# Scales of the weights by broadcast loads alone, in a 4-bit look-up projection with adapters, on one core

**Profile.** How to read it: one execution, slowest core, us unless ns; L and a number is a source line. 1 busy time by engine, 2 the same in 40 slices (tenths; PEclk the granted TensorE clock), 3 DMA queues, 4 the chain that set the end, 5 groups by cost and what they waited for, 6 DMA issues and landing times.

```text
span 91.4 us, 1905 instructions
## 1 busy us (share of the span) xinstructions
PE 78.2 (86%) x779; PEld 37.0 (41%) x779; DVE 76.2 (83%) x131; ACT 58.8 (64%) x48; POOL 4.6 (5%) x11
## 2 busy tenths in 40 slices
PE   5990699795999999999999499999999799998400
PEld 2330697123354444444444244342544355464100
DVE  0064999999999999999969699999999989595850
ACT  0000858279992995637079999999999999901000
POOL 1000139200000000000000000000000000000000
PEclk9999579999999999999999999999999999999975
DMA  0659999999999999999500002808392561947695
GB/s 7 86 224 345 246 428 419 419 423 416 423 423 409 427 427 258 197 229 226 122 4 0 0 11 113 346 0 335 124 396 70 210 249 72 380 183 290 276 402 240
DMA packets 5400, 22.52 MB, mean 246 GB/s; under 512 B 1072, under 2 KB 1328, under 8 KB 3984
## 3 DMA queue, kind: packets, MB, share of 16 engines
q1 hardware_dynamic: 4800, 22.22, 66.9%
q10 hardware_dynamic: 592, 0.18, 0.9%
HBM read 14.01 MB, written 8.39 MB: 245 GB/s over the span
## 4 chain that ended last, share of the span: by engine, by line
PE 57%; DVE 17%; ACT 11%; DMA 6%; issue 3%; ACTq 2%; DVEq 1%
PE ps L514 20%; PE ps L538 12%; PE ps L574 10%; ACT match L266 9%; PE ps L559 8%; DMA ids_sb<-ids 6%; DVE match L400 5%; PE ps L532 5%; DVE x_sb L429 4%; PE ps L551 2%; DVE code L379 2%; ACTq L216 1%; ACT scale_sb L276 1%; DVEq L110 1%; ACTq L284 1%
## 5 line engine op out<-in xcount | busy, mean ns | idle before, releaser
L514 PE MATMUL ps<-match,table 128*32 128x512 bf16 x512 | 31.5, 380 | 3.0 <-ACT match L266 2.3
L266 ACT ACTIVATE match<-code,value,nvalue 128x2048 bf16<-128x2048 uint16 x15 | 31.4, 2094 | 1.7 <-DVE code L379 1.7
L400 DVE TENSOR_SCALAR match<-code,value 128x2048 bf16<-128x2048 uint16 x41 | 30.7, 803 | 0.4
L514 PEld LDWEIGHTS ps<-match,table 128*32 128x32 f16 x512 | 12.6, 96 | 24.4 <-issue 6.4
L429 DVE TENSOR_TENSOR x_sb<-ps,x_sb 128x1024 f32<-128x1024 f32 x16 | 18.8, 1218 | 2.9 <-PE ps L574 2.8
L266 ACT ACTIVATE match<-code,ntop,value 128x2048 bf16<-128x2048 uint16 x8 | 16.8, 2096 | 0.0
L538 PE MATMUL ps<-w_sb,asel 128*128 128x256 f32 x48 | 13.6, 405 | 0.0
L574 PE MATMUL ps<-bxs,m_sb 32*128 32x512 f32 x64 | 10.3, 640 | 0.4 <-ACT m_sb L282 0.4
L538 PEld LDWEIGHTS ps<-w_sb,asel 128*128 128x128 f32 x48 | 8.1, 189 | 5.7 <-issue 4.7
L379 DVE TENSOR_SCALAR code<-words 128x1024 uint16<-128x1024 uint16 x24 | 8.6, 421 | 0.1
L559 PE MATMUL ps<-x_sb,bsel 128*32 128x512 f32 x64 | 8.1, 601 | 0.0
(11 more groups left out here) (51 smaller groups left out, 36.1 us busy)
## 6 DMA issues: line engine op xcount, KB each, us to landing
x_sb<-xT SPq DMA_DIRECT2D x8, 1024.0 KB, 18.1
outT<-x_sb SPq DMA_DIRECT2D x16, 512.0 KB, 2.8
scale_late<-scales SPq DMA_DIRECT2D x4, 512.0 KB, 29.4
words<-packed SPq DMA_DIRECT2D x1, 1024.0 KB, 18.1
words<-packed SPq DMA_DIRECT2D x1, 768.0 KB, 7.8
an_sb<-A SPq DMA_DIRECT2D x1, 512.0 KB, 3.9
bn_sb<-B SPq DMA_DIRECT2D x1, 512.0 KB, 7.2
words<-packed SPq DMA_DIRECT2D x1, 256.0 KB, 5.7
```

Source lines behind the costliest of these rows:

```text
L266: nc.scalar.activation(match[:, slot, j].rearrange("p n q o -> p (n q o)"), code[:, par, half_of].rearrange("p n q u o -> p (n q u o)"), A ...
L400: nc.vector.tensor_scalar(match[:, step % SLOTS_OF_MATCHES, j].rearrange("p n q o -> p (n q o)"), code[:, par, half_of].rearrange("p n q u ...
L514: last = nc.tensor.matmul(ps[t * KK:(t + 1) * KK, W_BANK[slot], :], table[:, j, k, :], columns, start=(j == ORDER[0] and k == 0), stop=(j ...
```

**Starting point.**

| | us |
|---|---|
| median of 3 runs | 92.95 (92.54 to 93.2) |
| the profiled execution's own time | 93.21 |
| its span in the profile | 91.4 |
| busy: TensorE (PE) / VectorE (DVE) / ScalarE (ACT) / GpSimd (POOL) | 78.2 / 76.2 / 58.8 / 4.6 |

**Reference program.**

```python
def _L0_cond_ref(x, A, B, adapter_ids):          # x (8, 256, 1024) f32, A (8, 1024, 16), B (8, 16, 1024)
    B_sel, A_sel = B[adapter_ids], A[adapter_ids]
    Bx = jnp.einsum('bni,bri->bnr', x, B_sel)
    return jnp.einsum('bnr,bor->bno', Bx, A_sel)     # * SCALING, which is 1

def _dequant(weight_packed, centroids, scales):  # (1024, 512) uint8, (16,), (1024, 16)
    hi = (weight_packed >> 4).astype(jnp.int32)
    lo = (weight_packed & 15).astype(jnp.int32)
    idx = jnp.stack([hi, lo], axis=-1).reshape(O, -1)
    return centroids[idx] * jnp.repeat(scales, 64, axis=1)

W = _dequant(weight_packed, centroids, scales)
x = x + jnp.einsum('bsk,ok->bso', cond(x), W)        # f32
```

**Modification.** All 16 steps' scales come as broadcast loads, in five pieces, each as a load for partitions 0 to 63 on SyncE's queue and one for partitions 64 to 127 on ScalarE's. The spreading by TensorE, the splitting into parts on ScalarE and GpSimd, the copies out of PSUM and three idle matmuls ahead of the first look-up are gone. One load of centroids, the ids and the adapter constants are issued by GpSimd. ScalarE makes the last compare of step 0, which VectorE made before; ScalarE's copies of `bxs` and of `m_sb` stand two steps later in its order, and Bx is added in other steps. A Relu of one column stands early on ScalarE. Declarations are left out of the diff.

```diff
...
 REDUCED = (0, 1, 14, 15)
 LOW, HIGH = 0, CPG - 1
-LOW_ON_ACT = [s for s in range(1, STEPS)]
+LOW_ON_ACT = [s for s in range(STEPS)]
 HIGH_ON_ACT = [s for s in range(STEPS // 2, STEPS)]
-BX_AT = {1: (0,), 2: (1,), 3: (2,), 4: (3, 4), 5: (5, 6), 6: (7,)}
+BX_AT = {1: (0, 1), 2: (2,), 3: (3,), 4: (4,), 5: (5,), 6: (6, 7)}
 SLOTS_OF_MATCHES = 3
 CATCH_UP = 3
...
 SPLIT = (QTS - 1) * ST
 OH = OQ // 2
-SPREAD = 2 * ST
+SCALE_PIECES = [(0, 2), (2, 4), (4, 8), (8, 12), (12, STEPS)]
+LATE_SCALES_AT = {3: 3, 5: 4}
 Y_AT = {8: (0,), 9: (1,), 10: (2,), 11: (3,), 13: (4,), 14: (5,), 15: (6,)}
 WARM_UP = 16
-KEEP_WARM = 3
 XP = 3
 STACKED = QTS - 1
-SR = 2 * STEPS
 SLOTS = P // RANK
 SLOT_PARTS = [(kx, km) for kx in range(XP) for km in range(XP)][:SLOTS]
...
-        scale_sb = sb("scale_sb", [P, 2, SUB * OQ], F32)
+        scale_sb = sb("scale_sb", [P, STEPS, SUB * OQ], F32)
...
             queue.dma_start(words[:, u0:u1, :], packed[:, u0:u1, :].unsqueeze(1)
                             .broadcast_to([KK, GROUPS, u1 - u0, WORDS])).then_inc(s_pk[piece], 16)
-        def load_centroids(queue, groups):
+        def load_centroids(queue, groups, done):
             place = lambda c: c // CPG * KK * CPG + c % CPG
             for g in groups:
                 low, high = place(2 * g), place(14 - 2 * g)
                 queue.dma_start(cent_sb[g:P:GROUPS, :].rearrange("p (h l) -> p h l", l=2),
-                                bass.AP(cent.tensor, low, [[CPG, KK], [high - low, 2], [1, 2]])).then_inc(s_cent, 16)
-        def load_scales(queue, parts):
-            for k in parts:
-                queue.dma_start(scale_f32[k * SR:(k + 1) * SR, :], scales.rearrange("q s n -> (q s) n")).then_inc(s_sc, 16)
-        def load_late_scales(queue, qt):
-            for q in range(2):
-                queue.dma_start(scale_late[q * P // 2:(q + 1) * P // 2, qt * ST - SPREAD:(qt + 1) * ST - SPREAD, :],
-                                scales[q, qt * ST:(qt + 1) * ST, :].partition_broadcast(P // 2)).then_inc(
-                                    s_late[qt - SPREAD // ST], 16)
+                                bass.AP(cent.tensor, low, [[CPG, KK], [high - low, 2], [1, 2]])).then_inc(done, 16)
+        def load_scales(queue, piece, q):
+            u0, u1 = SCALE_PIECES[piece]
+            queue.dma_start(scale_sb[q * P // 2:(q + 1) * P // 2, u0:u1, :],
+                            scales[q, u0:u1, :].partition_broadcast(P // 2)).then_inc(s_sc[piece], 16)
         @block.sync
         def _(sp):
             def load_x(c):
                 sp.dma_start(x_sb[:, c, :], xT[c * P:(c + 1) * P, :]).then_inc(s_x[c], 16)
-            load_centroids(sp, (0, 1))
+            load_centroids(sp, (0, 1), s_cent)
             sp.dma_start(an_sb[:, :], A).then_inc(s_a, 16)
             load_words(sp, 0)
             sp.dma_start(bn_sb[:, :], Bn).then_inc(s_b, 16)
-            load_scales(sp, (0, 1, 2))
+            load_scales(sp, 0, 0)
             load_words(sp, 1)
-            for c in range(4):
+            load_scales(sp, 1, 0)
+            for c in range(3):
+                load_x(c)
+            load_scales(sp, 2, 0)
+            for c in range(3, 5):
                 load_x(c)
             load_words(sp, 2)
-            for c in range(4, CH):
+            for c in range(5, CH):
                 load_x(c)
-            load_late_scales(sp, 2)
-            load_late_scales(sp, 3)
+            load_scales(sp, 3, 0)
+            load_scales(sp, 4, 0)
             y_out = outT.rearrange("(c q) t -> q c t", q=P)
             for i in range(2 * CH):
                 c, n = i // 2, i % 2 * HALF
...
                                      code[:, par, half_of].rearrange("p n q u o -> p (n q u o)"), ACT.Relu,
                                      bias=plus, scale=times).then_inc(s_act_match, 1)
-            def copy_scales(step):
-                if step >= SPREAD:
-                    return
-                act.wait_ge(s_sps, step + 1)
-                if step >= 2:
-                    act.wait_ge(s_w, step - 1)
-                nc.scalar.activation(scale_sb[:, step % 2, :], ps[:, Y_BANK + step % 2, :], ACT.Copy).then_inc(s_scp, 1)
             def copy_m(qt, first=0, last=OQ, steps=ST):
                 act.wait_ge(s_m, ST * qt + steps)
                 if qt >= 2:
...
                 nc.scalar.activation(m_sb[:, qt % 2, first:last], ps[:, M_BANK, first:last], ACT.Copy).then_inc(s_mc, 1)
             act.dma_start(con[:, 0:C_ADAPTER], consts[:, 0:C_ADAPTER].rearrange("(g k) n -> k g n", g=GROUPS)).then_inc(s_con, 16)
-            load_centroids(act, (2, 3))
-            act.dma_start(ids_sb[:, :], ids.partition_broadcast(P)).then_inc(s_ids, 16)
-            act.dma_start(con[:, C_ADAPTER:NCONST], consts[:, C_ADAPTER:NCONST]).then_inc(s_sides, 16)
-            mid = slice(SR, 2 * SR)
-            act.wait_ge(s_sides, 16)
-            act.wait_ge(s_own, 1)
-            for q in range(2):
-                nc.scalar.activation(pick_row[:, :, q, :], con[:, C_RANK:C_RANK + SPREAD].unsqueeze(2)
-                                     .broadcast_to([P, SPREAD, P // 2]), ACT.Copy, scale=own[:, q:q + 1]).then_inc(s_pick, 1)
-            act.wait_ge(s_sc, 16 * XP)
-            nc.scalar.activation(scale_parts[:, :], scale_f32[:, :], ACT.Copy).then_inc(s_first, 1)
-            act.wait_ge(s_split, 1)
-            nc.scalar.activation(scale_mid[:, :], scale_left[:, :], ACT.Copy).then_inc(s_mid, 1)
-            act.wait_ge(s_mid, 1)
-            nc.scalar.activation(scale_parts[mid, :], scale_mid[mid, :], ACT.Copy).then_inc(s_parts, 1)
+            load_centroids(act, (2,), s_cent)
+            load_scales(act, 0, 1)
+            load_scales(act, 1, 1)
+            act.wait_ge(s_zeros, 1)
+            nc.scalar.activation(early[:, :], zeros[:, 0:1], ACT.Relu)
+            load_scales(act, 2, 1)
             act.wait_ge(s_ag, 1)
             nc.scalar.activation(asel[:, :, :].rearrange("p c n -> p (c n)"),
...
                                  scale=1.0 - REDUCED[HIGH]).then_inc(s_nvalue, 1)
             act.wait_ge(s_nvalue, 2)
             for step in range(STEPS):
-                if step:
-                    copy_scales(step - 1)
+                if step in LATE_SCALES_AT:
+                    load_scales(act, LATE_SCALES_AT[step], 1)
                 if on_act(step, HIGH):
                     compare(step, HIGH)
+                if step == max(BX_AT) + SLOTS_OF_MATCHES:
+                    act.wait_ge(s_own, 1)
+                    act.wait_ge(s_bx, 1)
+                    for b in range(BPG):
+                        nc.scalar.activation(bxs[:, b * SEQ:(b + 1) * SEQ], ps[:, BX_BANK, b * SEQ:(b + 1) * SEQ],
+                                             ACT.Copy, scale=own[:, b:b + 1]).then_inc(s_bxs, 1)
+                if step % ST == SLOTS_OF_MATCHES and step > ST:
+                    copy_m(step // ST - 1)
                 if on_act(step, LOW):
                     compare(step, LOW)
                 if step == 1:
...
                     nc.scalar.activation(bsel[:, :, :].rearrange("p c n -> p (c n)"),
                                          ps[:, Y_BANK + 2:Y_BANK + 4, :].rearrange("p b n -> p (b n)"),
                                          ACT.Copy).then_inc(s_bsel, 1)
-                if step == max(BX_AT) + 1:
-                    act.wait_ge(s_own, 1)
-                    act.wait_ge(s_bx, 1)
-                    for b in range(BPG):
-                        nc.scalar.activation(bxs[:, b * SEQ:(b + 1) * SEQ], ps[:, BX_BANK, b * SEQ:(b + 1) * SEQ],
-                                             ACT.Copy, scale=own[:, b:b + 1]).then_inc(s_bxs, 1)
-                if step % ST == 1 and step > ST:
-                    copy_m(step // ST - 1)
             copy_m(QTS - 1, 0, OH, ST // 2)
             copy_m(QTS - 1, OH, OQ)
         @block.gpsimd
         def _(pool):
             nc.gpsimd.memset(zeros[:, :], 0.0).then_inc(s_zeros, 1)
+            load_centroids(pool, (3,), s_cent_last)
+            pool.dma_start(ids_sb[:, :], ids.partition_broadcast(P)).then_inc(s_ids, 16)
+            pool.dma_start(con[:, C_ADAPTER:NCONST], consts[:, C_ADAPTER:NCONST]).then_inc(s_sides, 16)
             pool.wait_ge(s_con, 16)
             nc.gpsimd.tensor_scalar(mask[:, :], con[:, C_CODE:C_CODE + 1], 2 * EACH / CPG, None,
...
             pool.wait_ge(s_osum, 1)
             nc.gpsimd.tensor_tensor(own[:, :], own_sums[:, 0, :], own_sums[:, 1, :], ALU.add).then_inc(s_own, 1)
-            last = slice(2 * SR, XP * SR)
-            pool.wait_ge(s_sc, 16 * XP)
-            pool.wait_ge(s_first, 1)
-            nc.gpsimd.tensor_tensor(scale_left[:, :], scale_f32[:, :], scale_parts[:, :], ALU.subtract).then_inc(s_split, 1)
-            pool.wait_ge(s_split, 1)
             pool.wait_ge(s_chosen, 1)
             nc.gpsimd.tensor_tensor(table[:, :, :, :],
                                     con[:, C_DELTA:C_DELTA + KK].unsqueeze(1).unsqueeze(1).broadcast_to([P, CPG, PARTS, KK]),
```

(42 more changed lines are left out.)

**Effect.** Slower: a run takes 14.5% more time than it did.

The changed kernel takes 106.62 us (median of 4 runs, 105.7 to 107.32) against 92.91 us (92.54 to 93.2): a ratio of 1.145, 95% interval 1.135 to 1.154. It is 13.7 us slower; the forecast was 89.0 us, 87.0 to 91.8. The profiled execution took 107.32 us, its span is 105.5 us.

The account below looks back on a forecast made before the run. The prediction took VectorE to set the pace around the change: 92.95 - 2.7 (first compares) - 0.9 (ids) - 1.3 (ScalarE ahead at step 8) + 1.0 (load traffic) = 89.05, so 89.0 us; 87.0 to 91.8 in 8 of 10 cases.

Parts of the forecast that it names:

- Late x, charged 1.0 us: Load traffic: about 2 MB more moves, the last chunk of x comes 4 to 9 us later, costing 1.0 us.
- Two queues for the two halves: Scale loads keep the low rate; TensorE waits over 5 us in steps 1 to 6; about 94.5 us; slower 0.06.
- With the Bx and M copies later, ScalarE enters step 8 ahead: Into step 8: ScalarE, without copies of scales and with later Bx and M copies, recovers 1.3 of VectorE's 1.9 us idle.
- First compares, 2.7 us gained: VectorE's start: six compares at 0.71 us, 4.3 us, instead of seven in 6.98 us beside GpSimd's work; gain 2.7 us.
- Ids, half of 1.78 us: Ahead of the first compares: ids on GpSimd's queue come sooner, saving half of VectorE's 1.78 us wait, 0.9 us.
- The sum without the loads: Whole kernel: 92.95 us less gains of 2.7, 0.9 and 1.3 us, leaving out the 1.0 us charged for load traffic.

**Why the prediction was wrong.**

The kernel got 13.7 us slower, 92.91 to 106.62 us, for two reasons. The larger is that the scales are loaded into 64 partitions at a time: with the same bytes loaded over all 128 partitions it took 98.1 us, about 8 us less, and with the second reason out of the way the difference was 9.2 us (100.6 against 91.3 us). The second is that ScalarE's copies of M moved two steps later: with them alone put back it took 100.6 us, about 6 us less. With both out it took 91.3 us, 1.6 us faster than before the change.

- **Late x, charged 1.0 us: the step that failed, by its size.** The prediction saw that half-partition loads ran at about 210 GB/s at a full DMA share and that x would come 4 to 9 us later than "its 35 us", and then charged 1 us. Two things were mis-sized. The last chunk of x had landed at 39.0 us before, not at 35. And the change puts 3 MB of half loads ahead of the last chunk or beside it, not the 2 MB of added bytes: at 210 GB/s these need 15 us. It landed at 55.0 us, 16 us later than before, and TensorE waited 10.5 us in all for x. Full-span loads of the same bytes brought the landing to 44.9 us, 10 us earlier, where the step from 210 to 420 GB/s is worth 7.5 us for 3 MB. The rest fits the lowest stretch, 50 to 55 us, with 154 GB/s at a DMA share of 0.95, less than half of 420; why it is lower there was not tested. With 1 MB of ScalarE's half loads issued behind x the kernel took 101.9 us: 4.5 us for something nobody needed yet. In place of the 1.0 us charged, the half loads cost 8.3 to 9.2 us.
- **Two queues for the two halves.** The prediction left it open whether the low rate stays with two queues, and priced that at 94.5 us as the strongest way to slower. It did stay: 293, 236 and 154 GB/s in stretches of the changed kernel, where 420 is the rate otherwise. TensorE then waited over 5 us for x, as that way supposed, but the price was too low: 100.6 us with nothing else wrong, 106.62 us with the late copies of M. The Trainium skill, page "SBUF — State Buffer", section on the DMA port swizzle, says that partitions 0 to 63 reach only half of the 16 ports. The Trainium skill's page "DMA: Bandwidth & Descriptors", section "Rules for kernel authors", says that loads to two halves serialize, and to use one 128-partition transfer. The rates here agree: 417 to 420 GB/s with loads over 128 partitions, at most 293 GB/s in the same stretches with pairs of half loads on two queues.
- **"With the Bx and M copies later, ScalarE enters step 8 ahead": wrong for M, and the second step that failed.** This step was to bring 1.3 us, and the later copies of M cost 5.8 to 7.1 us. The prediction asked what the copy makes ScalarE wait for, and not who waits for the copy: TensorE cannot start the next quarter in the bank of M before it. Placed at step 11 between two compares of 2.09 us, the copy ties TensorE's projection of step 8 to ScalarE's work of steps 10 and 11, and ScalarE, with 4.2 us of compares a step, has no such lead. Without scale traffic TensorE waited 4.84 and 2.1 us for it and then ran at a granted clock of 0.50, which is 1.2 GHz, until about 60 us; putting the copies back gave 7.1 us. The other half of the step held: without scale traffic, with M copied as before and Bx still copied late, step 8 began 1.8 us further ahead than step 0 had, against the 1.3 us forecast. What moving the Bx copies alone did was not tried; no wait for them shows on TensorE.
- **First compares, 2.7 us gained: right.** Six took 4.07 us against a forecast 4.3 (seven took 6.98 before). That GpSimd's work beside them was what made them slow fits, since it was idle during them in every kernel that ran at 0.68 us, but it was not tried alone.
- **Ids, half of 1.78 us: right in the ids, lost elsewhere.** Nothing waits for them now. But VectorE then waited 1.93 us for the adapter constants, so only 0.5 us of the 1.78 was left, and the words came 2.76 us too late with 1 MB of upper-half scales sent ahead of them or beside them: the first compare started 2.4 us later than before. In the two kernels without scale traffic it started 0.9 and 0.3 us earlier than before; that one of them meets the 0.9 us forecast says little, as that number was half of a wait and not the time of a load.
- **The sum without the loads.** Less the charge for loads it was 88.05 us; without scale traffic and with M copied as before the kernel takes 87.3 us. The gains on the engines were read rightly in total, with the reservation that this kernel also moves 1.8 MB less than the one before. Three idle matmuls ahead of the first look-up stayed out in every kernel tried; what they did was not measured by itself.

**What to carry to other kernels.**

When a load is split, split it by time or columns and keep all 128 partitions in every transfer. Here loads for half of them kept the total at 154 to 293 GB/s where 420 was to be had, and what was queued behind it on either queue came later. The full-span loads tried here give the upper partitions the wrong scales; a layout in which one transfer fills all 128 partitions with their own rows was not tried. In a transfer-bound stretch, price each load by how much later the last needed byte lands, and follow that time to the engine that waits, before adding up what engines gain. Before a PSUM copy is moved later on an in-order engine, find who overwrites the bank. Do not put the copy behind work of later steps that this consumer does not yet need, unless the copying engine runs that far ahead.

**What the runs showed of the hardware.**

- While broadcast loads into 64 partitions were in flight, alone or mixed with loads of x, the total was 154 to 293 GB/s with the DMA share at 0.95 or more, against 417 to 420 GB/s for the same bytes into 128 partitions, though each source row was read twice as often there.
- During a wait of TensorE of 4.8 us that began at 51.0 us, the granted clock was 1.00 from 51 to 53 us, 0.57 from 53 to 55 us and 0.50 (1.2 GHz) from 55 to 60 us, and 1.00 (2.4 GHz) again from 61 us. In the changed kernel its mean was 0.66 from 55 to 60 us, behind the wait for x of 3.5 us: the look-up behind it took 3.13 us instead of 1.73. A stall costs more than its own length.
- Two small loads moved to GpSimd did not land later than before. The ids landed 3.1 us after their issue, against 5.1 us on ScalarE's queue, and were issued 0.7 us earlier too; the adapter constants took 6.2 against 5.5 us and landed 0.1 us earlier.
